# A recurrence with an expert layer behind it: two semaphores for a step's sum, whole-array matmuls at both ends, a float32 router

### What does this kernel compute?

```python
xp = einsum('bld,de->ble', x, Wx)             # B=2, L=512, D=128
def step(h, xt): h = tanh(xt + h @ Wh); return h, h
hs = scan(step, cond * 8, xp over L)          # 512 dependent steps, h is (2, 128)
expert = argmax(hs @ Wr + br)                 # one of 8 experts per token
h = gelu(einsum('bsd,edh->bseh', hs, W1) + b1)        # H = 384
y = einsum('bseh,ehd->bsed', h, W2) + b2
out = x + y of the chosen expert
```

### What does the change do?

Each of a step's two tiles adds to a semaphore of its own, and ScalarE waits for both. The filler ahead of the first step has 3584 columns in whole-array matmuls, where it had 5120 in pairs of tiles; the last chunk's masks, passes and filler are whole-array matmuls too. The router takes the states and `Wr` in float32, in slot 0 of the next chunk and not in slot 1; with it masks, products with masks and passes begin a slot earlier, and the last two steps' states are split in slot 1, after that slot's routing. In all slots but those with a projection there are 6 passes; before, six of them had 7.

```diff
-PARTS = ((16, 0, 16), (30, 16, 30), (0, 30, 32))
+PARTS = ((16, 0, 16), (30, 16, 30), (1, 30, 32))
-S_ROUTE = 1
+S_ROUTE = 0
-S_XP = (10, 16, 22, 28)
+S_XP = (9, 15, 21, 27)
-ROOM = [0 if s < S_MM else 4 if s in S_XP else 7 if s < S_MM + 7 else 6 for s in range(C)]
+ROOM = [0 if s < S_MM else 4 if s in S_XP else 6 for s in range(C)]
-    return 192 if ROOM[s] < 7 else 128
+    return 192
-FILL_FIRST, FILL_ROUTING, FILL_MASKING = 5120, 2048, 512
+FILL_FIRST, FILL_ROUTING, FILL_MASKING = 3584, 2048, 512
-        summed = sem("summed")
+        summed = [sem(f"summed_{i}") for i in range(TILES)]
...
             def step(t, q, s):                       # ScalarE
-                act.wait_ge(summed, TILES * (t + 1))
+                for i in range(TILES):
+                    act.wait_ge(summed[i], t + 1)
                 nc.scalar.activation(state[:, q, s, :], pre[:, q, s * B:(s + 1) * B], ACT.Tanh).then_inc(s_ready, 1)
...
             # VectorE: route
-                    dve.wait_ge(logits_made, N // TILE * (c + 1))
+                    dve.wait_ge(logits_made, c + 1)
             # (bias br_up became br_sb; the split of Wr is gone)
                 if s == S_HM + 2:
+                    dve.wait_ge(lo_ready, len(PARTS) * (c + 1))
...
                 for s in range(C):                   # VectorE, main loop
+                    ffn_slot(c - 1, 1 - q, s)
                     split_slot(c, s)
-                    ffn_slot(c - 1, 1 - q, s)
...
-            split_states(LAST, len(PARTS) - 1)
+            add_residual(NCH - 2, 0)
             for s in range(C):
                 ffn_slot(NCH - 1, 1, s)
-                if s == S_STORE:
-                    add_residual(NCH - 2, 0)
+                if s == PARTS[-1][0]:
+                    split_states(LAST, len(PARTS) - 1)
...
-            def tiled(out, weights, moving, made, **flags):
-                for i in range(TILES):
-                    half = slice(i * TILE, (i + 1) * TILE)
-                    one = nc.tensor.matmul(out[half], weights[:, half], moving, **flags)
+            def tiled(out, weights, moving, made, whole=False, **flags):
+                size = 128 if whole else TILE
+                for i in range(128 // size):
+                    own = slice(i * size, (i + 1) * size)
+                    one = nc.tensor.matmul(out[own], weights[:, own], moving, **flags)
                     if made is not None:
-                        one.then_inc(made, 1)
+                        one.then_inc(made, TILES * size // 128)
...
             # TensorE: step
-                tiled(pre[:, q, s * B:(s + 1) * B], Wh_sb, last, summed, start=False, stop=True, skip_group_check=True)
+                for i in range(TILES):
+                    own = slice(i * TILE, (i + 1) * TILE)
+                    nc.tensor.matmul(pre[own, q, s * B:(s + 1) * B], Wh_sb[:, own], last, start=False, stop=True,
+                                     skip_group_check=True).then_inc(summed[i], 1)
...
                 if s == S_ROUTE:
-                    pe.wait_ge(lo_ready, len(PARTS) * (c + 1))
-                    for i in range(N // TILE):
-                        for part in range(2):
-                            nc.tensor.matmul(z[own, 1, 64:64 + E], chunk_hi[:, own], Wr_pair[:, part, :], ...)
-                        nc.tensor.matmul(z[own, 1, 64:64 + E], chunk_lo[:, own], Wr_low[:, :], ...)
+                    if c == LAST:
+                        pe.wait_ge(s_ready, T)
+                    nc.tensor.matmul(z[0:N, 1, 64:64 + E], state[:, q, :, :].rearrange("p s b -> p (s b)"), Wr_sb,
+                                     start=True, stop=True).then_inc(logits_made, 1)
...
-            keep_busy(spare, FILL_FIRST)
+            keep_busy(spare, FILL_FIRST, True)
...
             # masks, passes and biases: `c == LAST` is given for `whole`
             # filler of the last chunk: keep_busy(..., True)
```

More of the change, by code:

```diff
@@ L22 @@
 UP = 2.0 ** 10
-PRE = 2.0 ** 8
 WUP = 2.0 ** 6
 FFN_SCALE = UP * WUP
-PARTS = ((16, 0, 16), (30, 16, 30), (0, 30, 32))
+PARTS = ((16, 0, 16), (30, 16, 30), (1, 30, 32))
 LAST = NCH - 1
-S_ROUTE = 1
+S_ROUTE = 0
 S_MASK = S_ROUTE + 2
@@ L61 @@
 S_STORE = 2
-S_IDENT = 2
 PIECE = 256
@@ L112, in build @@
         busy = sb("busy", [D, 2, D], F16)
-        Wr_pair = sb("Wr_pair", [D, 2, E], F16)
-        Wr_low = sb("Wr_low", [D, E], F16)
-        br_up = sb("br_up", [N, E])
         W1_pair = sb("W1_pair", [D, 2, E * H], F16)
@@ L168, in build @@
         busy_ready = sem("busy_ready")
-        wr_cast = sem("wr_cast")
-        wr_split = sem("wr_split")
-        br_ready = sem("br_ready")
         w1_cast = sem("w1_cast")
@@ L299, in first_chunk_slot @@
                     nc.scalar.mul(b_part[:, own], b_sb[:, own], WUP).then_inc(b_cast, 1)
[L300 to L303, removed]
             act.dma_start(head_h_sb[:, :], head_h).then_inc(head_h_loaded, 16)
@@ L348, in ffn_slot @@
                 if c == 0 and s == S_ROUTE:
-                    dve.wait_ge(br_ready, 1)
+                    dve.wait_ge(small_loaded, 16)
                 if s == S_ROUTE:
-                    dve.wait_ge(logits_made, N // TILE * (c + 1))
-                    nc.vector.tensor_tensor_reduce(out=logit[:, :], in0=z[0:N, 1, 64:64 + E], in1=br_up[:, :],
+                    dve.wait_ge(logits_made, c + 1)
+                    nc.vector.tensor_tensor_reduce(out=logit[:, :], in0=z[0:N, 1, 64:64 + E], in1=br_sb,
                                                    scale=1.0, scalar=-3.0e38, op0=ALU.add, op1=ALU.max,
@@ L437, in _ @@
                 split_slot(0, s)
[L438 to L441, removed]
             for c in range(1, NCH):
@@ L476, in step, with keep_busy @@
                     last = cond_sb
-                tiled(pre[:, q, s * B:(s + 1) * B], Wh_sb, last, summed, start=False, stop=True, skip_group_check=True)
-            def keep_busy(bank, left):
+                for i in range(TILES):
+                    own = slice(i * TILE, (i + 1) * TILE)
+                    nc.tensor.matmul(pre[own, q, s * B:(s + 1) * B], Wh_sb[:, own], last, start=False, stop=True,
+                                     skip_group_check=True).then_inc(summed[i], 1)
+            def keep_busy(bank, left, whole=False):
                 stream = busy[:, :, :].rearrange("p i d -> p (i d)")
@@ L482, in keep_busy @@
                     n = min(left, 2 * D)
-                    tiled(bank[:, 2 * N:2 * N + n], busy[:, 0, :], stream[:, 0:n], None, start=True, stop=True)
+                    tiled(bank[:, 2 * N:2 * N + n], busy[:, 0, :], stream[:, 0:n], None, whole, start=True, stop=True)
                     left -= n
@@ L490, in ffn_pass @@
                             pe.wait_ge(onehotT_ready, c + 1)
-                        tiled(z[:, k % 2, 0:N], b_part[:, k * 128:(k + 1) * 128], onehotT[:, :], z_made,
+                        tiled(z[:, k % 2, 0:N], b_part[:, k * 128:(k + 1) * 128], onehotT[:, :], z_made, c == LAST,
                               start=False, stop=True)
                     else:
-                        tiled(y[:, 0:N], b_part[:, H:H + D], onehotT[:, :], y_made, start=False, stop=True)
+                        tiled(y[:, 0:N], b_part[:, H:H + D], onehotT[:, :], y_made, c == LAST, start=False, stop=True)
                 elif layer == 0:
@@ L508, in ffn_pass @@
                     tiled(z[:, k % 2, 0:N], W1_pair[:, part % 2, own], (hm_hi, hm_lo)[part // 2][:, e, :], None,
-                          start=(e == 0 and part == 0), stop=False)
+                          c == LAST, start=(e == 0 and part == 0), stop=False)
                 else:
@@ L518, in ffn_pass @@
                     tiled(y[:, 0:N], W2_pair[:, part % 2, own], (gm_hi, gm_lo)[part // 2][:, k, e, :], None,
-                          start=(k == 0 and e == 0 and part == 0), stop=False)
+                          c == LAST, start=(k == 0 and e == 0 and part == 0), stop=False)
             def ffn_slot(c, q, s):
                 if c == 0 and s == S_ROUTE:
-                    pe.wait_ge(wr_cast, 2)
-                    pe.wait_ge(wr_split, 1)
+                    pe.wait_ge(small_loaded, 16)
                     pe.wait_ge(idents_cast, 1)
                 if s == S_ROUTE:
-                    pe.wait_ge(lo_ready, len(PARTS) * (c + 1))
-                    chunk_hi = hi[:, q, :, :].rearrange("p s b -> p (s b)")
-                    chunk_lo = lo[:, q, :, :].rearrange("p s b -> p (s b)")
-                    for i in range(N // TILE):
-                        own = slice(i * TILE, (i + 1) * TILE)
-                        for part in range(2):
[L533 to L536, removed]
+                    if c == LAST:
+                        pe.wait_ge(s_ready, T)
+                    nc.tensor.matmul(z[0:N, 1, 64:64 + E], state[:, q, :, :].rearrange("p s b -> p (s b)"), Wr_sb,
+                                     start=True, stop=True).then_inc(logits_made, 1)
                 for half in range(2):
@@ L543, in ffn_slot @@
```

(11 more changed lines are left out.)

### What did one profiled run look like?

One profiled execution on the slowest core, in us unless ns is written; L12 is line 12 of the kernel. 1 busy time (PEld: TensorE's weight loads), 2 busy tenths in 40 slices (PEclk: granted clock), 3 DMA queues, 4 the chain that ended last, 5 costly groups with the idle time before them and its releaser, 6 DMA issues.

```text
span 315.6 us, 19308 instructions
## 1 busy us (share of the span) xinstructions
PE 309.2 (98%) x8944; PEld 227.1 (72%) x8944; DVE 108.2 (34%) x556; ACT 118.7 (38%) x672; POOL 1.1 (0%) x15
## 2 busy tenths in 40 slices
PE   8999999999999999999999999999999999999994
PEld 6667777777777777777777777777777777777773
DVE  0673332232332323233242423324142332323343
ACT  2783333343333333333333333334333333433330
POOL 1000000000000000000000000000000000000000
PEclk9999999999999999999999999999999999999999
DMA  7700000000000000000000000000000000000000
GB/s 250 268 5 3 4 8 4 4 6 5 8 4 9 2 4 8 4 9 4 6 5 4 8 4 7 4 4 8 4 6 5 8 5 4 8 4 6 4 8 7
DMA packets 4399, 5.81 MB, mean 18 GB/s; under 512 B 2656, under 2 KB 2912, under 8 KB 4320
## 3 DMA queue, kind: packets, MB, share of 16 engines
q1 hardware_dynamic: 4176, 4.53, 4.4%
q10 hardware_dynamic: 144, 0.07, 0.1%
HBM read 4.07 MB, written 0.52 MB: 15 GB/s over the span
## 4 chain that ended last, share of the span: by engine, by line
PE 97%; issue 1%; DVE 1%; ACT 0%; DVEq 0%
PE pre L461 44%; PE spare L461 24%; PE z L461 14%; PE y L461 13%; PE mask L461 2%; PE z L533 0%; PE z L535 0%; DVE onehot L363 0%; DVE cand L356 0%; DVE first L360 0%; DVE logit L352 0%; DVE busy L427 0%; DVE y_sb L412 0%; ACT state L258 0%; DVE hi L333 0%
## 5 line engine op out<-in xcount | busy, mean ns | idle before, releaser
L461 PE MATMUL spare<-busy 128*64 128x256 f16 (+3 forms) x1560 | 162.1, 259 | 1.2 <-DVE busy L427 1.2
L461 PEld LDWEIGHTS pre<-state,head_h_sb 128*64 128x64 f32 x2044 | 101.1, 134 | 80.4 <-ACT state L258 59.0
L258 ACT ACTIVATE state<-pre 128x2 f32<-128x2 f32 x512 | 88.1, 172 | 185.5 <-PE pre L461 178.7
L461 PE MATMUL pre<-state,head_h_sb 128*64 128x2 f32 x2044 | 144.8, 208 | 0.1
L461 PEld LDWEIGHTS spare<-busy 128*64 128x64 f16 x1560 | 81.7, 114 | 1.8 <-DVE busy L427 1.2
L461 PE MATMUL y<-gm_hi,W_pair 128*64 128x64 f16 x1536 | 53.3, 196 | 1.6 <-issue 1.6
L461 PE MATMUL z<-hm_hi,W_pair 128*64 128x64 f16 x1536 | 50.6, 196 | 0.0
L461 PEld LDWEIGHTS y<-gm_hi,W_pair 128*64 128x64 f16 x1536 | 39.0, 113 | 1.7 <-issue 1.7
L322 DVE CUSTOM_DVE_ANT_0 g_lo<-g,g_hi 128x64 f16<-128x64 f32 x48 | 10.8, 224 | 82.6 <-ACT g L283 82.6
L461 PEld LDWEIGHTS z<-hm_hi,W_pair 128*64 128x64 f16 x1536 | 37.7, 113 | 0.2 <-DVE hm_hi L370 0.2
L333 DVE CAST hi<-state 128x32 f16<-128x32 f32 (+2 forms) x48 | 8.4, 175 | 72.7 <-ACT state L258 72.6
(11 more groups left out here) (62 smaller groups left out, 144.4 us busy)
## 6 DMA issues: line engine op xcount, KB each, us to landing
W_sb<-in_W_dram SPq DMA_DIRECT2D x3, 512.0 KB, 5.0
W_sb<-in_W_dram SPq DMA_DIRECT2D x6, 256.0 KB, 6.2
out_dram<-y_sb SPq DMA_DIRECT2D x16, 32.0 KB, 1.5
x_sb<-in_xT_dram SPq DMA_DIRECT2D x1, 480.0 KB, 8.3
b_sb<-in_bias_dram SPq DMA_DIRECT2D x1, 256.0 KB, 8.5
head_x_sb<-in_head_x_dram SPq DMA_DIRECT2D x1, 96.0 KB, 2.4
head_h_sb<-in_head_h_dram ACTq DMA_DIRECT2D x1, 65.0 KB, 2.2
small_sb<-in_small_dram SPq DMA_DIRECT2D x1, 8.0 KB, 8.2
```

Source lines behind the costliest of these rows:

```text
L258: nc.scalar.activation(state[:, q, s, :], pre[:, q, s * B:(s + 1) * B], ACT.Tanh).then_inc(s_ready, 1)
L461: one = nc.tensor.matmul(out[half], weights[:, half], moving, **flags)
```

### How fast was the old version?

| | |
|---|---|
| median of 3 runs | 317.65 us |
| profiled execution, own time | 317.85 us |
| its span in the profile | 315.6 us |
| granted TensorE clock | 1.00 |
| TensorE matmul busy | 309.2 us (98%), 8944 instructions |
| TensorE weight load busy | 227.1 us (72%), 8944 instructions |
| VectorE busy | 108.2 us (34%), 556 instructions |
| ScalarE busy | 118.7 us (38%), 672 instructions |

### What was expected?

The prediction took the recurrence's latency, 0.58 us a step, to bound the kernel between first and last step. Its sum was 317.65 − 1.1 (beginning) − 0.4 − 1.5 (end) = 314.6 us, range 309 to 319 us.

### Did it help?

New time over old: 1.0857, so slower.

The changed kernel takes 344.71 us (median of four runs, 344.5 to 345.0) against 317.55 us for the kernel before in the same comparison: ratio 1.0857, 95% interval 1.0838 to 1.0876. It is 27 us slower where 3 us faster was forecast. The profiled span grew from 315.6 to 343.1 us, by 27.5 us.

The account below looks back on a forecast made before the run.

Parts of the forecast that it names:

- What bounds the kernel: Between first and last step, the latency of the recurrence from tanh to tanh: 0.58 us, 512 times, 297 of 315.6 us.
- The second wait: ScalarE before each tanh: tile 0's signal arrives first, the added wait passes while tile 1 finishes; 0 us per step.
- The strongest way to the other side: The second wait costs ScalarE 15 ns in each of 512 steps, 7.7 us, making 322 us; slower overall given 0.23.
- The gain that two semaphores might bring: Between product's end and tanh: the 0.08 us could shrink by some ns if two counts on one semaphore hinder each other.
- The beginning: Filler before the first step: 14 whole matmuls for 20 pairs start it 1.2 us sooner; 1.1 us counted after slower steps.
- The end: After the last step: 0.4 us from the split leaving the router's path, 1.5 us from TensorE's 1.63 us stop.
- The slots: Within the steps: passes and filler fit into the same 0.58 us, so moving passes between slots changes nothing.

### Why was the prediction wrong?

**The main cause.** As each of a step's two tiles now has a semaphore of its own, ScalarE waits twice in each of 512 steps: once in a separate instruction, here for the tile that is done last, and only behind it does the tanh get under way. That makes a step 641 ns long where it was 581, 30.7 us in all; with one semaphore and one wait put back alone, the kernel took 314.2 us where the whole change took 344.7 and the kernel before 317.2.

**What bounds the kernel.** The forecast said that the loop of product, signal, tanh and signal sets the pace, at 0.58 us a step. That held: 225 ns from tanh to product, 334 from there to the last signal and 22 from the signal to the tanh are the 581 ns of a step before, and 225, 333 and 83 the 641 ns after. A longer way from signal to tanh came back at its full length in every step, while the busy share of every engine fell (TensorE's matmuls from 98% to 92%, ScalarE from 38% to 35%).

**The second wait: the step that failed.** The forecast held that tile 0's signal comes first, so that the added wait passes while tile 1 finishes, and put it at 0 us a step. The signals do come 43 ns apart. But the wait that becomes an instruction of its own is the one named last in the source, here that for tile 1, the later signal. It starts 21 ns behind that signal, takes 17 ns, and the tanh starts 44 to 45 ns after its end: 82 to 83 ns from the signal to the tanh, where a tanh that carries its wait itself starts 22 to 23 ns behind the signal. The difference is the 60 ns. The forecast reasoned about two signals and never asked which of two waits the tanh carries.

Even with the waits the other way round the forecast's 0 was wrong. Then the lone wait is tile 0's, it starts 42 ns earlier, and the kernel took 323.1 us: about 17 ns a step remain (598 ns for 581), for 83 ns behind tile 0's signal is 41 ns behind tile 1's, and not 22 to 23. The lead of 43 ns is less than the 60 ns that it has to hide. As an estimate from these numbers, a second wait would be free if its signal led by some 60 ns; leads between 43 ns and one of long standing were not measured. With the lone wait set on a semaphore that had been set before the first step, the kernel took 314.4 us. With that old wait carried by the tanh and the sum's wait standing alone, it took 344.4 us.

The Trainium skill, Perfetto Trace Analysis, section "DVE / Act Engine Instruction", tells that an instruction such as the tanh is decoded and pushed into a wait queue first and meets its semaphores there, while its section "Sequencer-only Instruction" has an instruction that the sequencer runs alone wait in the sequencer, which turns to the next one only afterwards. The traces agree: a tanh that carries its wait starts 22 to 23 ns behind the signal, and one behind a lone wait 44 to 45 ns behind the end of that wait. By the page's steps the tanh is decoded and pushed in this time; the runs show only its length.

**The strongest way to the other side.** As the strongest way to a slower kernel the forecast named a cost of the second wait in each of 512 steps, at 15 ns, which gives 322 us. The place was right, the size was not: it measured 60 ns. That the 15 ns is close to what the better order of the two waits costs (17 ns) is luck, as nothing in the forecast led to either.

**The gain that two semaphores might bring.** The forecast left open that two counts on one semaphore hinder each other. The signals are 42 to 43 ns apart, on one semaphore as on two: no gain. The Trainium skill, TensorE: Matmul & The Clock Gate, section "The cost: per-tile semaphore tail", has each increment of a matmul add 26.3 ns, one after the other. Two increments are there with either kind of semaphore, and the distance measured here is larger than the page's figure. No run here had a single increment per step.

**The beginning.** Forecast: 1.1 us earlier, as 14 whole-array filler matmuls stand ahead of the first step and no longer 20 pairs. In both kernels one of them (a pair, or a whole matmul) starts every 213 ns, and the first projection started 1.14 us earlier (4.304 for 5.447 us), but the first tanh only 0.83 us earlier (5.04 for 5.87 us). With one semaphore and the rest of the change it started at 4.97 us, 0.90 us earlier, and 0.45 us of that is left at the fourth tanh (7.16 for 7.61 us), as the first two steps take 0.80 us in place of 0.58. The term was more than twice too large: the recurrence now begins before TensorE has its full pace, and this takes back about half.

The record of the granted clock in the trace begins at 6.46 us in that kernel and at 5.42 us, ahead of the first step's product, in the kernel before; it begins at 1.00 (2.4 GHz) both times. The 1.00 that the profile prints for the stretches ahead of it has no record behind it, and the lengths of the instructions speak against it: six filler matmuls took 0.83 us at first and 0.50 us from the fourth slot on. Only one execution of the kernel before was traced, so it is open whether the full pace comes later because of the shorter filler or by the chance of the execution. The Trainium skill, TensorE: Matmul & The Clock Gate, section "Part 1: The HAM clock gate", has TensorE run at 1.2 GHz before it has been busy and at 2.4 GHz after. The trace agrees by the lengths: before the record begins, filler matmuls of 256 columns started every 213 ns; behind it, at about 7 us, they started every 109 to 112 ns. The lower level itself stands in no record of these stretches.

**The end.** Forecast: 0.4 us for the router, which no longer waits for a split of the states, and 1.5 us for a stop of TensorE among the last passes, 1.9 us together. Measured in the kernel with one semaphore and the rest of the change: the router starts 0.23 us behind the start of the last tanh, before 0.63: 0.4 us, as said. From the start of the last tanh to the end of the span it is 10.39 us, before 12.75: 2.4 us. Both stops of TensorE for which the profile names no wait (0.45 and 1.63 us before) are gone. Against that, the weight loads for the low parts' products with masks now wait 0.63 us for VectorE where it was 0.15. Whole matmuls are hardly faster by themselves: 16 whole ones took 0.63 us, 32 tiles of the same work 0.67. A block of them with its low parts starts 0.70 to 0.73 us behind the one before it, where it was 0.76 to 0.79; over six blocks that is some 0.4 us, an estimate from these starts. That whole matmuls are what ended the two stops was not tested apart from the rest of the change.

**The slots.** Forecast: nothing from moving work between the slots. That held: with one semaphore the median step is 581 ns as before, with router, masks and passes a slot earlier.

All else taken together, the forecast without the second wait, 314.6 us, met the 314.2 us of the kernel with one semaphore. In part that is luck: the gain at the beginning was put too high by 0.6 us and the one at the end too low by 0.5.

### What carries over to other kernels?

On ScalarE, the only engine measured, an instruction that carries its only wait starts close behind the signal (22 to 23 ns here); a further wait becomes an instruction ahead of it, and when that one is released last, the work starts 83 ns behind the signal. In a latency-bound loop let one semaphore count all the signals, and where there must be two waits, see to it that the latest signal is the one which the working instruction carries itself (here: the wait named first in the source). A saving at the ends is earned once, a cost in the step 512 times: price the smallest edit in the loop first.

### What did the runs show of the hardware that had not been expected?

- Signal to tanh: 22 to 23 ns if the tanh carries the wait, 82 to 83 ns if a separate wait on the same signal stands ahead of it (21 to the wait, 17 the wait, 44 to 45 behind it).
- A step's two float32 products signal 42 to 43 ns apart, though they are issued only 6 to 7 ns apart. In one step of the kernel before, each is two matmul instructions: the first ones start 356 and 349 ns ahead of the tanh, the second ones, which carry the signals, 277 and 270 ns ahead.
- TensorE's waiting does not show in the chain of waits when filler covers it: 97% of the chain lay on TensorE before the change and 63% after it, though the loop through ScalarE set the period both times.
